# GpSimd makes the one-hots of the third quad of every trip in the message stage

## The diff under test

GpSimd makes the four one-hots of the third quad of every trip, each by one 128x128 comparison with the column of destinations as its scalar; VectorE makes only those of the first. TensorE waits for a new semaphore before the third quad. GpSimd starts on them as soon as TensorE has finished the third quad of the trip before.

```diff
--- before.py
+++ after.py
@@ -187,6 +187,7 @@
         ring_out = [signal(f"ring_out{u}") for u in range(U)]
 
         edge_out = [signal(f"edge_out{u}") for u in range(2)]
+        marked = signal("marked")
 
 
 
@@ -1867,6 +1868,16 @@
                                              values[ds(i * U + 4 * q, 4), :, :].rearrange("a e f -> e a f")).then_inc(ring_in[q].sem, 16)
                         trips(sp, body)
 
+                    @block.gpsimd
+                    def _(pool):
+                        def body(i, first):
+                            if not first:
+                                pool.wait_ge(quad_done.sem, quad_done.at(i * QUADS - 1))
+                            for c in range(4):
+                                mark = pool.tensor_scalar(onehot[:, 8 + c, :], iota_row[:, :], dl_s[:, ds(i * U + 8 + c, 1)], None, ALU.is_equal)
+                            mark.then_inc(marked.sem, 1)
+                        trips(pool, body)
+
                     @block.scalar
                     def _(act):
                         def body(i, first):
@@ -1889,7 +1900,7 @@
                                 j = i * U + 4 * q
                                 if not first:
                                     dve.wait_ge(quad_done.sem, quad_done.at(n - 3))
-                                if q % 2 == 0:
+                                if q == 0:
                                     dve.tensor_tensor(onehot[:, 4 * q:4 * q + 4, :], iota_row[:, :].unsqueeze(1).to_broadcast([P, 4, P]),
                                                       dl_s[:, ds(j, 4)].unsqueeze(2).to_broadcast([P, 4, P]), ALU.is_equal).then_inc(onehot_ready.sem, 1)
                                 dve.wait_ge(ring_in[q].sem, ring_in[q].at(16 * (i + 1)))
@@ -1906,8 +1917,10 @@
                         def body(i, first):
                             blocks = step_blocks(pe, i * U)
                             for q in range(QUADS):
-                                if q % 2 == 0:
-                                    pe.wait_ge(onehot_ready.sem, onehot_ready.at(i * 2 + q // 2 + 1))
+                                if q == 0:
+                                    pe.wait_ge(onehot_ready.sem, onehot_ready.at(i + 1))
+                                elif q == 2:
+                                    pe.wait_ge(marked.sem, marked.at(i + 1))
                                 else:
                                     pe.wait_ge(evac.sem, evac.at(i * 2 + q // 2 + 1))
                                 pe.wait_ge(mixed.sem, mixed.at(i * QUADS + q + 1))
@@ -1919,7 +1932,8 @@
                         trips(pe, body)
                 quad_done.base += ALL_QUADS
                 mixed.base += ALL_QUADS
-                onehot_ready.base += 2 * TRIPS
+                onehot_ready.base += TRIPS
+                marked.base += TRIPS
                 evac.base += 2 * TRIPS
                 squared.base += HALF * TRIPS
                 for s in ring_in[0:QUADS]:
```

## The computation

```python
# per layer, L = 2, H = 8 heads of HS = 16
att = edge_softmax(a, dst, n)                            # [E, 8]
msg = (m * att[:, :, None]).reshape(-1, H * HS)          # [E, 128], m = value rows of the edges
hag = jax.ops.segment_sum(msg, dst, num_segments=n)      # [N, 128]
```

## The kernel as it stood

| | before |
|---|---|
| median of 3 runs | 5859.92 us (5858.63 to 5863.2) |
| the profiled execution | 5854.34 us, span 5852.3 us |
| busy over the span: PE / DVE / ACT / POOL | 3447.5 / 2301.2 / 1107.0 / 3188.8 us |
| mean granted clock of TensorE, share of full speed | 0.659 |
| one-hots by VectorE (line 1893), both layers | 104 instructions, 4406.9 to 5710.3 us |
| multiply by VectorE (line 1896), first layer | 104 instructions, 70.5 us busy |
| one-hots by ScalarE (lines 1878, 1881), first layer | 66.2 + 32.8 us busy |
| matmuls (line 1916), first layer | 832 records, 101.8 us busy |
| GpSimd from 4406 to 4526 us | 0.00 us busy |

### Profiler output for the unedited kernel

The page is one execution under the profiler, slowest core; times in us unless marked ns, Lnnn a source line. Parts: engine busy times, 40 slices in busy tenths (PEclk is TensorE's granted clock), DMA queues, the critical chain, the costliest instruction groups (busy, mean ns, idle before and its releaser), DMA issues. The chain is left out here.

```text
span 5852.3 us, 64388 instructions
## 1 busy us (share of the span) xinstructions
PE 3447.5 (59%) x15913; PEld 2664.6 (46%) x15913; DVE 2301.2 (39%) x4984; ACT 1107.0 (19%) x2304; POOL 3188.8 (54%) x3405
## 2 busy tenths in 40 slices
PE   2777677767757777544654426655527166555373
PEld 2777555545546775433443322244417122444262
DVE  6222333333343334311121124444467344444685
ACT  0000222232231111000100003311107134111062
POOL 0777577757746773677477742077720420677303
PEclk9555688888875556655655557755659587655586
DMA  1222244435534332222322239955526399555263
GB/s 38 54 53 53 71 123 121 121 94 121 124 89 114 105 105 86 90 53 53 113 79 53 53 91 377 398 158 162 162 58 194 101 362 427 157 162 160 76 180 86
DMA packets 600943, 772.39 MB, mean 132 GB/s; under 512 B 89735, under 2 KB 507001, under 8 KB 588065
## 3 DMA queue, kind: packets, MB, share of 16 engines
q1 hardware_dynamic: 480000, 492.16, 25.2%
q0 software_dynamic: 120608, 276.12, 18.4%
HBM read 416.10 MB, written 351.82 MB: 131 GB/s over the span
## 5 line engine op out<-in xcount | busy, mean ns | idle before, releaser
L395 POOL DMA_INDIRECT arena<-table,idx_s x3128 | 2966.3, 948 | 1747.7 <-issue 914.1
L632 PE MATMUL ps<-arena,onehot 128*128 x4160 | 1059.5, 401 | 665.8 <-POOLq L391 631.4
L632 PEld LDWEIGHTS ps<-arena,onehot 128*128 128x128 f32 x4160 | 851.0, 285 | 803.5 <-issue 803.3
L373 DVE TENSOR_TENSOR onehot<-ps,dl_s 128x512 f32<-128x512 f32 x520 | 356.1, 687 | 813.2 <-PE ps L632 777.0
L1722 PE MATMUL ps<-ident,onehot 128*128 128x128 f32 x832 | 206.3, 396 | 434.5 <-DVE onehot L373 434.4
L1682 DVE TENSOR_TENSOR arena<-arena,ps 128x128 f32<-128x128 f32 x832 | 184.2, 283 | 559.3 <-POOLq L391 464.0
L1733 PE MATMUL ps<-arena 128*128 x1664 | 382.8, 404 | 11.3 <-issue 9.5
L802 DVE SCALAR_TENSOR_TENSOR arena<-ps,vecs,arena 128x256 f32<-128x256 f32 x208 | 100.6, 484 | 677.5 <-ACT arena L781 673.5
L1722 PEld LDWEIGHTS ps<-ident,onehot 128*128 128x128 f32 x832 | 135.3, 199 | 489.9 <-DVE onehot L373 489.8
L1733 PEld LDWEIGHTS ps<-arena 128*128 128x128 f32 x1664 | 334.7, 298 | 47.8 <-issue 43.5
L1602 PE MATMUL ps<-arena,XT 32*128 32x512 f32 x1600 | 303.6, 888 | 69.0 <-DVE XT L1626 42.2
(11 more groups left out here) (325 smaller groups left out, 4445.8 us busy)
## 6 DMA issues: line engine op xcount, KB each, us to landing
table<-arena SPq DMA_DIRECT2D x96, 2048.0 KB
values<-arena SPq DMA_DIRECT2D x832, 64.0 KB
arena<-values SPq DMA_DIRECT2D x208, 256.0 KB
arena<-table,idx_s POOLq DMA_INDIRECT x3128
arena<-edge_times SPq DMA_DIRECT2D x208, 128.0 KB, 3.5
edge_part<-arena SPq DMA_DIRECT2D x208, 128.0 KB
table<-arena SPq DMA_DIRECT2D x50, 512.0 KB
arena<-edge_part SPq DMA_DIRECT2D x98, 256.0 KB, 2.9
```

The source lines that it names most:

```text
L373: is_dst = dve.tensor_tensor(onehot[:, 4 * q:4 * q + 4, :], iota.unsqueeze(1).to_broadcast([P, 4, P]), dl_s[:, ds(j, 4)].unsqueeze(2).to_b ...
L395: pool.indirect_dma_start(ring[:, ds(t % RING * 2 * H, width)], None, tab, bass.IndirectOffsetOnAxis(ap=idx_s[:, t:t + 1], axis=0)).then_i ...
L632: mm = pe.matmul(accf[:, ds(b, P)], o, ring[:, ds(slot, H)], start=False, stop=False, skip_group_check=True)
```

## A guess before measuring

It took VectorE to bound the quick stretches and loads the slow ones; with VectorE and GpSimd taking turns, a trip grows from 4.7 to 4.95 us, 13 us over 52 trips, giving 5873 us, range 5840 to 5900.

## On the chip

New time over old: 1.0024, so close to no change.

The changed kernel took 5872.51 us (5863.6 to 5878.08, 19 runs) beside 5857.99 us for the kernel before on the same chip. The ratio is 1.0024, with a 95% interval of 1.0017 to 1.0031: slower by 14.5 us.

A forecast was written before the change was run, and what follows sets the result against it.

The forecast's parts named there:

- the slower side: Whole kernel: the change makes it slower by over 0.2%; chance 0.47, against 0.28 for faster and 0.25 for within 0.2%.
- the sum that led to the number: Message stages: a trip grows from 4.7 to 4.95 us, 0.25 more, which makes 13 us in 52 trips.
- the two engines disturb each other: Message stages: whether GpSimd can compute beside VectorE, whose instructions read two SBUF tensors, decides; exclusion was held for likelier.
- the two take turns: Message-stage trip: VectorE's 3.39 us plus GpSimd's 1.2 to 1.6 make 4.6 to 5.0, more than the 4.08 replaced.
- it may start almost a trip ahead: GpSimd's third-quad comparisons: they may start almost a trip early, so their 1.2 to 1.6 us a trip alone cost nothing.
- 0.3 to 0.4 us a comparison: GpSimd's four 128x128 comparisons: expected length of each, 1.2 to 1.6 us a trip; a copy of that shape took 293 ns.
- the other side: Message stages: engines run undisturbed, a trip takes about 4.35 us, ending at 5842 us; faster by over 0.2% had 0.28.
- the quick stretches: Parts of the first message stage before the change at 4.36 us a trip, said to be bound by VectorE.

## Looking back

### Why the prediction came out right, and where its reasoning was wrong

**The main cause.** GpSimd's four comparisons and TensorE's return to the same tile form a loop that is as long as the trip. GpSimd may overwrite the third quad's one-hots only when TensorE has used them. In the changed kernel's trace 20 of the 52 sets of four take 3.15 us, and about 1.4 us pass until the next four start. That is 4.5 us, and the stage before made a trip in 4.52 us, so nothing is left to spare. When VectorE stretches a set further, TensorE stands still. It waited for the 13 sets (of 52) that took 3.44 to 4.36 us, and for none that took 3.27 us or less. These waits add up to 10.0 us, and the two message stages grew by 10.0 us, from 234.0 to 244.0. With a second tile for these one-hots and nothing else changed, the kernel took 5850.22 us, a ratio to the kernel before of 0.9995 (0.9985 to 1.0004), where the changed kernel stands at 1.0024 (1.0017 to 1.0031). GpSimd's work and the new semaphore were still there, and GpSimd's comparisons were even longer (938 ns in the mean of the first stage, 818 with one tile).

**The forecast number held, and its closeness is luck.** The forecast was 5873 us in a range of 5840 to 5900; 5872.51 us were measured. The chances leaned to the slower side, for the reason that GpSimd and VectorE disturb each other. The disturbance is a true half of the cause, but the sum that led to the number was not the one that the chip pays. It went from 4.7 us a trip to 4.95. The two stages together show 234.0/52 = 4.50 us before and 244.0/52 = 4.69 after. Both trips were put too long by 0.2 to 0.3 us, which cancels in the forecast growth of 13 us. The growth was 10.0 us between these two profiles and 14.5 us by the medians.

**Right: the two engines disturb each other.** The prediction said that what decides is whether GpSimd can compute beside VectorE, whose instructions read two tensors in SBUF. With one of VectorE's operands read from PSUM (whatever stood there, in the same shapes), the comparisons of the changed kernel fell from 818 to 604 ns in the mean, 591 to 621 ns over all, and the kernel took 5847.76 us. By the loop's count that is 2.34 us for four and a trip that has room. The Trainium skill, page "SBUF — State Buffer", section "SBUF: two separate sides", says that the two engines share a port pair and that a VectorE instruction with two SBUF inputs and a GpSimd instruction that reads SBUF exclude each other. The traces agree with the condition: beside the PSUM form nothing stretches.

**Wrong: the two take turns, and VectorE's 3.39 us plus GpSimd's 1.2 to 1.6 replace 4.08.** The trip is not the sum of the two. VectorE's multiplies stayed at 695 ns (689 before), and VectorE stood waiting for TensorE for 21.6 us of the first stage instead of 0.3. The kernel with two tiles is plainer still. Its first stage lasted from 4411.7 to 4525.0 us by the matmul starts, 4.36 us a trip, while five instructions of 0.69 us and four undisturbed comparisons of 0.59 us make 5.8 us. They cannot have excluded each other for their whole length. In a block with nothing else running, 20 multiplies took 13.0 us beside GpSimd's comparisons (12.0 us with one operand in PSUM), while fewer than ten comparisons passed. The same section of the Trainium skill says that whichever starts first holds the pair for its whole instruction and the other fully blocks; here the measurement decides, and it shows GpSimd held up and VectorE slowed by about a twelfth.

**Wrong: it may start almost a trip ahead, so GpSimd's length alone costs nothing.** This is the step that failed most. The wait that lets GpSimd start early is the same wait that ties it to TensorE's last use of its tile. The allowance is a trip less the return of 1.4 us, so 3.1 us of 4.52, and four comparisons at 818 ns need 3.3 us in the mean.

**Mis-sized: 0.3 to 0.4 us a comparison.** It was taken from a copy of that shape at 293 ns. The comparison takes 595 ns alone and 818 beside VectorE. At 0.35 us the four would have needed 1.4 us and, by the same allowance of 3.1 us, the loop would not have bound.

**Mis-sized: the other side, 5842 us if the engines run undisturbed.** The prediction let VectorE bind the quick stretches. With the third quad's comparisons left out altogether, on any engine, the kernel took 5849.55 us, ratio 0.9992 (0.9982 to 1.0002). There TensorE is busy for 100.2 us of the 114.4 between the first and the last matmul of the first stage, and VectorE's waits for value rows rose from 20.2 to 27.8 us. There was little to win, 4 us by the medians and at most 10.5 by the interval, and the loop to lose. What fills TensorE's remaining 14.5 us is left open. The profile puts 11.3 of them down to VectorE's products. Whether the loads behind these set the gap was not shown. Loading TensorE's block registers half a trip earlier in the kernel before left the gap (14.9 us) and the time (5850.52 us) as they were.

**What stays open.** The disturbance and the single tile are both needed for the loss: removing either one brings the time back to that of the kernel before (ratios 0.9995 and 0.9991). How much of the loss a given stretch causes depends on when GpSimd starts. With TensorE's registers loaded earlier in the changed kernel the comparisons grew to 1005 ns, most trips of both stages took 5.56 us, and the kernel took 5899.98 us. What sets GpSimd's start against VectorE's work was not found.

### What to carry to other kernels

Before giving work to an idle engine, add up the loop that it closes: its work, measured beside its neighbours, plus the time until the consumer hands the buffer back. If that comes near the period of the loop, give the new producer two buffers first; here one more tile of 128x512 won back the whole loss, though no clear gain over the kernel before came of it. Take the longest sets of work for this sum and not the mean alone: here only the sets above 3.4 us cost anything. And price the best case by leaving the work out, which here showed that some 4 us were to be had.

### What the runs showed of the hardware that was not expected

- A 128x128 comparison in f32 with one column as scalar takes 595 ns on GpSimd alone, where a copy of that shape took 293 ns; four in a row take 2.34 us.
- Beside VectorE instructions of 128x512 with two SBUF inputs it took about 1.3 us (ten in 13 us) and up to 1.67 us, while these took 721 ns in the mean. With one input in PSUM the comparison kept its length (605 ns), and VectorE's instructions took 678 ns. In these runs most of the loss fell on GpSimd.
- An earlier register load on TensorE's queue did nothing in one kernel (5850.52 us beside 5851.2) and went with 48.8 us more than the kernel before in the changed kernel (14.5 us more without it). There the work of GpSimd and VectorE lay in the same part of every trip shown.
